# Search rounds counted on VectorE and ScalarE, fewer weight loads, and an earlier first batch

## The edit

Four edits come together.

1. **The rounds beside the experts count elsewhere.** VectorE adds up its hits while it marks them (`accum_out`): of all 768 keys for the first tried value, and of the first 384 for the second. ScalarE adds up the signs of all 768 for the third, and of the other 384 for the second. TensorE gets three short products (2 or 3 columns) in place of 20. The steps `take` and `all` are gone from the order lists. The own search keeps its form.
2. **Constants for this**, made by VectorE: 11 small memsets near the end of attention, and two 128 x 128 matrices in the own search's second round.
3. **Weight loads.** `W_up` is loaded once for its four experts; `W_down` and `b_down` lie in one array and come in one DMA.
4. **The start.** xT is loaded first, the taps in one DMA second, xr third. TensorE makes 10 products of 512 columns on a zeroed tile before anything else, and 16 more after the product for `wqkv` in the first batch.

```diff
-        ORDER2 = [("Q", "try0"), ("F", "x"), ("Q", "add0"), ("Q", "take0"), ("D", "down0"), ("Q", "all0"), ("I", "mask"),
-                  ("Q", "digit0"), ("Q", "try1"), ("D", "down1"), ("D", "down2"), ("I", "cnt"), ("D", "out"),
-                  ("Q", "add1"), ("I", "reach"), ("Q", "take1"), ("F", "up0"), ("Q", "all1"), ("Q", "digit1"),
...
+        ORDER2 = [("Q", "try0"), ("F", "x"), ("Q", "add0"), ("D", "down0"), ("I", "mask"), ("Q", "digit0"),
+                  ("Q", "try1"), ("D", "down1"), ("D", "down2"), ("I", "cnt"), ("D", "out"), ("Q", "add1"),
+                  ("I", "reach"), ("F", "up0"), ("Q", "digit1"), ("Q", "try2"), ("F", "up1"), ("I", "cum"), ("F", "up2"),
+                  ("Q", "add2"), ("I", "idx"), ("Q", "digit2"), ("Q", "end")]
...
             def load_x(b):
+                eng.dma_start(xT[:, b.par, :], x_cols[b.index(), :, :]).then_inc(x_in[b.par], 16)
+                if first(b):
+                    eng.dma_start(wc[:, :, :], tok_w).then_inc(S["wc_in"], 16)
                 eng.dma_start(xr[:, b.par, :, :], x_rows[b.index(), :, :, :]).then_inc(xr_in[b.par], 16)
...
-                    hold(eng, "up_ps", e.count(3, 3, back=4))
                     hold(eng, "dn_ps", e.count(1, 1, back=4))
...
+                    g = e.quarter()
+                    if e.k % GS == 0:
+                        eng.dma_start(wup[:, g % 4, :], w_up[g, :, :]).then_inc(wup_in[g % 4], 16)
+                    eng.dma_start(wdn[:, e.slot, :, :], w_down[e.index(), :, :].rearrange("(k p) d -> p k d", p=FC)
+                                  ).then_inc(wdn_in[e.slot], 16)
...
+            def count_signs(r):
+
+                need(eng, "third_done", r.done + 1)
+                need(eng, "total_ps", r.done)
+                eng.activation(tried_hits[2], r.keys(), ACT.Sign, scale=-1.0, bias=third[:, 2:3], accum_out=sign_counts[:, 1:2])
+                eng.activation(signs_spare[:, 0:KEYS - OWN_KEYS], r.keys()[:, OWN_KEYS:KEYS], ACT.Sign, scale=-1.0,
+                               bias=third[:, 1:2], accum_out=sign_counts[:, 0:1]).then_inc(S["signs_done"], 1)
...
+            eng.wait_ge(S["warm_done"], 1)
+            warm_up(10)
...
+                        warm_up(16)
...
+            def sum_counts(r):
+                p_three = p_total[:, 0:TRIED]
+                need(eng, "hits_done", (r.done + 1) * (TRIED - 1))
+                eng.matmul(p_three, same_expert_all[:, :], signed_half[:, :], start=True, stop=False, skip_group_check=True)
+                eng.matmul(p_three[:, 0:2], same_expert_all[:, :], hit_counts[:, :], start=False, stop=False, skip_group_check=True)
+                need(eng, "signs_done", r.done + 1)
+                eng.matmul(p_three[:, 1:3], half_expert_all[:, :], sign_counts[:, :], start=False, stop=True, skip_group_check=True
+                           ).then_inc(S["total_ps"], 1)
...
+            def count_three(r):
+
+                need(eng, "search_step", r.steps(0))
+                need(eng, "total_ps", r.done)
+                need(eng, "signs_done", r.done)
+                eng.tensor_tensor(third[:, :], ahead[:, :], gained[:, 0:1].to_broadcast([128, TRIED]), ALU.add
+                                  ).then_inc(S["third_done"], 1)
+                need(eng, "third_done", r.done + 1)
+                for i, n in enumerate((KEYS, OWN_KEYS)):
+                    eng.tensor_scalar(tried_hits[i][:, 0:n], r.keys()[:, 0:n], third[:, i:i + 1], None, ALU.is_ge, ALU.add,
+                                      accum_out=hit_counts[:, i:i + 1]).then_inc(S["hits_done"], 1)
+                move_base(r)
...
```

More of the change, by code:

```diff
@@ L72, in audio_tower_kernel @@
         ident = sb("ident", [128, 128])
+        warm = sb("warm", [128, 512], f16)
         cen = sb("cen", [128, 128])
@@ L162, in audio_tower_kernel @@
         half_keys = sb("half_keys", [128, EG], f16)
-        third = sb("third", [128, 1])
+        same_expert_all = sb("same_expert_all", [128, 128], f16)
+        half_expert_all = sb("half_expert_all", [128, 128], f16)
+        signed_half = sb("signed_half", [128, TRIED], f16)
+        hit_counts = sb("hit_counts", [128, 2], f16)
+        sign_counts = sb("sign_counts", [128, 2], f16)
+        digit_unit = sb("digit_unit", [128, LOW_ROUNDS, TRIED])
+        third = sb("third", [128, TRIED])
         ladder = sb("ladder", [128, TRIED])
@@ L225, in audio_tower_kernel @@
         xr_in = [sem("xr_in0"), sem("xr_in1")]
-        w_in = [sem(f"w_in{k}") for k in range(4)]
+        wup_in = [sem(f"wup_in{k}") for k in range(4)]
+        wdn_in = [sem(f"wdn_in{k}") for k in range(4)]
         x_got = [sem("x_got0"), sem("x_got1")]
@@ L792, in third_signs @@
                 need(eng, "bykey_ps", r.done)
[L793 removed]
+                eng.activation(tried_hits[2], r.keys(), ACT.Sign, scale=-1.0, bias=third[:, TRIED - 1:TRIED]
+                               ).then_inc(S["signs_done"], 1)
+            def count_signs(r):
[4 more added lines that the diff above has]
+                               bias=third[:, 1:2], accum_out=sign_counts[:, 0:1]).then_inc(S["signs_done"], 1)
             for n in range(ROUNDS):
@@ L818, in part2 @@
                     if r:
[L819 to L824, removed]
+                        count_signs(r)
                 if (stage, what) == ("I", "reach"):
@@ L833, in _, with warm_up @@
         def _(eng):
+            def warm_up(n):
+                for _ in range(n):
+                    eng.matmul(pst[:, :], warm[:, 0:128], warm[:, :], start=True, stop=True, skip_group_check=True)
+            eng.wait_ge(S["warm_done"], 1)
+            warm_up(10)
             eng.wait_ge(S["consts_pool"], FIRST_CONSTS)
@@ L1046, in part2 @@
                     keep_busy(10 if e.index() == 0 else (8, 6, 4, 1)[turns])
-                if stage == "Q" and what[:-1] in ("add", "all"):
+                if stage == "Q" and what[:-1] == "add":
                     r = Turn(e, int(what[-1])).round
-                    if r and what[:-1] == "add":
+                    if r:
                         if r.n == 0:
                             need(eng, "thr_done", e.m + 1)
+                            need(eng, "search_consts", 7 + LOW_ROUNDS * 2)
                         need(eng, "inside_done", e.count(1, 1, back=0 if int(what[-1]) >= 2 else 1))
-                        add_hits(r)
-                    if r and what[:-1] == "all":
-                        add_all(r)
+                        sum_counts(r)
                 if (stage, what) == ("Q", "end") and e.k == EG - 1:
@@ L1416, in try_three @@
                 need(eng, "signs_done", r.done)
-                eng.tensor_tensor(third[:, :], ahead[:, TRIED - 1:TRIED], gained[:, :], ALU.add).then_inc(S["third_done"], 1)
+                eng.tensor_tensor(third[:, TRIED - 1:TRIED], ahead[:, TRIED - 1:TRIED], gained[:, :], ALU.add
+                                  ).then_inc(S["third_done"], 1)
                 for i in range(TRIED - 1):
```

73 lines of the change are left out of this document (46 added, 27 removed), and 6 rows, old and new, of tables (EARLY2, ORDER2).

## The program it belongs to

```python
h = relu(tanh(conv9(x) * scale) + bias)      # scale: 1/norm of the 9-token window; 742 tokens, 128 features
h = h + linear_attention(layernorm(h))       # 8 heads with decay, state carried over the tokens
h = h + experts(layernorm(h))

# experts, over all 16*742 = 11872 tokens
Sm = softmax(xf @ W_router + b_router)        # 32 experts
G, idx = top_k(Sm.T, k=371)                   # each expert takes its 371 best tokens
up   = xf[idx] @ W_up[group]  + b_up          # 8 groups of 4 experts share one W_up: 128 x 341
out  = silu(up) @ W_down[expert] + b_down     # 341 x 128, one per expert
y.at[idx].add(G * out)
```

## Baseline

| | us |
|---|---|
| median of 3 runs | 937.34 |
| the profiled execution | 946.62 |
| its span, first to last instruction | 944.3 |
| TensorE busy in it | 805.4 (85%) |
| VectorE busy | 616.3 (65%) |
| ScalarE busy | 506.7 (54%) |
| GpSimd busy | 402.2 (43%) |
| granted TensorE clock, mean | 0.895 |

### Profiler output for the unedited kernel

One profiled execution on the slowest core, in us unless ns is written; L12 is line 12 of the kernel. 1 busy time (PEld: TensorE's weight loads), 2 busy tenths in 40 slices (PEclk: granted clock), 3 DMA queues, 4 the chain that ended last, 5 costly groups with the idle time before them and its releaser, 6 DMA issues. The chain is left out here.

```text
span 944.3 us, 24255 instructions
## 1 busy us (share of the span) xinstructions
PE 805.4 (85%) x8156; PEld 632.0 (67%) x8156; DVE 616.3 (65%) x2242; ACT 506.7 (54%) x1071; POOL 402.2 (43%) x434
## 2 busy tenths in 40 slices
PE   5899999999999999999985448889778887797881
PEld 4687778777887778877764336667566666576661
DVE  3568888898888988888885765646535554432320
ACT  2667768777687677776764534434334443322220
POOL 6122332223221232213322004755677666758884
PEclk9899999999999999999997558658879787889996
DMA  4001211212021120211111103323334333434432
GB/s 114 2 2 44 65 38 49 64 42 63 21 63 63 42 63 21 63 56 49 47 37 56 23 23 83 70 52 58 74 69 80 64 69 65 76 64 74 87 47 22
DMA packets 70503, 51.02 MB, mean 54 GB/s; under 512 B 10241, under 2 KB 66817, under 8 KB 70433
## 3 DMA queue, kind: packets, MB, share of 16 engines
q1 hardware_dynamic: 50976, 36.37, 13.2%
q0 software_dynamic: 19456, 13.74, 10.4%
HBM read 29.84 MB, written 20.23 MB: 53 GB/s over the span
## 5 line engine op out<-in xcount | busy, mean ns | idle before, releaser
L651 POOL DMA_INDIRECT out_dram<-tqk,idx x96 | 155.4, 1619 | 72.8 <-DVE tqk L1553 40.8
L641 POOL DMA_INDIRECT f<-token_rows,idx x96 | 97.0, 1010 | 59.4 <-issue 50.9
L868 PE MATMUL pa<-wc,xT 128*128 128x128 f32 x768 | 104.0, 280 | 7.2 <-DMA wc<-in_L_tok_kernel_dram 6.1
L589 POOL TENSOR_TENSOR wnorm<-wnorm,expo 128x6 f32<-128x6 f32 x16 | 21.2, 1322 | 204.8 <-DVE wnorm L1192 176.5
L868 PEld LDWEIGHTS pa<-wc,xT 128*128 128x128 f32 x768 | 95.9, 196 | 7.5 <-issue 7.5
L1080 PE MATMUL po<-qb 114*128 114x128 f32 (+1 forms) x576 | 86.3, 308 | 0.8 <-ACT qb L814 0.8
L935 PE MATMUL pst<-sv,kt 128*128 128x136 f32 x352 | 76.8, 300 | 7.9 <-DVE state L1293 7.2
L1080 PEld LDWEIGHTS po<-qb 114*128 114x128 f32 (+1 forms) x576 | 78.7, 214 | 1.5 <-issue 1.4
L935 PEld LDWEIGHTS pst<-sv,kt 128*128 128x128 f32 x352 | 55.4, 190 | 27.0 <-DVE state L1293 15.0
L1279 DVE TENSOR_TENSOR P<-scores,causal 128x512 f32<-128x512 f32 x96 | 65.9, 687 | 4.5 <-PE scores L922 2.6
L734 ACT ACTIVATE qb<-f,turn_of 128x384 f32<-128x384 f32 x128 | 67.8, 601 | 0.0
(11 more groups left out here) (245 smaller groups left out, 1925.2 us busy)
## 6 DMA issues: line engine op xcount, KB each, us to landing
token_rows<-row SPq DMA_DIRECT2D x16, 480.0 KB, 3.0
xT<-in_x_cols_dram SPq DMA_DIRECT2D x17, 388.0 KB, 3.5
out_dram<-h SPq DMA_DIRECT2D x16, 384.0 KB, 3.1
spare<-in_L_ffn_W_up_dram SPq DMA_DIRECT2D x32, 170.5 KB
qb<-in_L_ffn_W_down_dram SPq DMA_DIRECT2D x32, 114.0 KB
xr<-in_x_rows_dram SPq DMA_DIRECT2D x17, 192.0 KB, 2.9
qb<-in_L_ffn_W_down_dram SPq DMA_DIRECT2D x32, 56.5 KB
f<-token_rows,idx POOLq DMA_INDIRECT x96
```

Source lines behind the costliest of these rows:

```text
L641: eng.indirect_dma_start(out=xg[0:n, e.par, t, :], out_offset=None, in_=rows[:, :], in_offset=bass.IndirectOffsetOnAxis(ap=idx[0:n, e.slot ...
L651: eng.indirect_dma_start(out=out_rows, out_offset=bass.IndirectOffsetOnAxis(ap=idx[0:n, e.slot, t:t + 1], axis=0), in_=yw[0:n, e.par, t, : ...
L868: eng.matmul(dst, xT[:, b.par, a:a + C], wc[:, t, :], start=(t == 0), stop=False)
```

## Timing with the edit

The edit saved 2.8% of the run time.

The kernel after takes 909.97 us (median of 4 runs, 909.04 to 913.51), the kernel before beside it 937.0 (935.54 to 937.86). The ratio is 0.9715, 95% interval 0.968 to 0.975: faster by 27 us. The forecast was 909 us.

The account below looks back on a forecast made before the run. It took the experts as bounded by GpSimd's floor of 9.7 us an iteration plus waits behind held products. -5.0 + 0.4 - 7 - 19 = -30.6 us on the profiled 946.6; -28 on the median gives 909 us, range 893 to 937.

Parts of the forecast that it names:

- The start: Kernel's beginning: earlier convolution on a warm TensorE and products that keep the clock up, -5.0 us, between 0 and -6.5.
- Constants: Memsets near attention's end and two 128 x 128 operations in the own search: +0.4 us, between 0 and 1.
- Counting: Rounds beside the experts: VectorE's sums take 1.8 us, ScalarE's 1.9; a round's chain goes from 2.3 to about 2.7.
- Group 0: First expert group, three rounds an iteration: five iterations from 13.9 us to 12.4, -7 us.
- Groups 1 and 2: Middle expert groups, two rounds an iteration: 16 iterations from 11.6 us to 10.4, -19 us.
- The last group: Expert group without a search, near GpSimd's floor at 106.8 us: unchanged.
- Weight loads: SyncE's four issues an expert become one or two, 341 KB to 213: no gain of its own.
- The held products: Experts' rounds: results late after recorded products, 2.6 us each, 8 times; 21 us gone or turned into slack.
- the floor is reached: Rival: GpSimd never starves, groups 1 and 2 at 9.9 us an iteration, group 0 at 11.2; 897 us, chance 0.20.
- The counting chain takes the place: Rival: the rounds' counting replaces the products as limit, iterations stay at 11.5 us; 931 us, chance 0.19.
- The clock goes down with the work: Rival: TensorE, doing less in the experts, stays at half clock, 12.6 us an iteration; 948 us, slower, chance 0.11.

Follow-up runs that it names:

- e4: The kernel before with only the start's edit (taps in one DMA, new order of loads, 10 and 16 warm products); ratio 0.9946 to before.
- x5: The kernel after with 19 old products put back in every round beside the experts, their result unused; ratio 1.0142 to before.
- y1: The kernel after without the products that only keep TensorE busy ahead of each expert's transposes (the first expert's 10 stay); ratio 0.9665 to before, 909.7 us.
- x6: The kernel after with twice as many products that only keep TensorE busy ahead of an expert's transposes; ratio 0.9841 to before, 919.8 us.
- e3: The kernel before with only the new weight loads (w_up once for four experts, w_down with b_down in one DMA); ratio 0.9972 to before.
- z1: The kernel before with weights loaded for the first four experts alone, the other 28 computed with these; output not the model's; ratio 0.9971 to before.
- e2: The kernel before with only the counting rounds (accumulating hits and signs, three short products, new orders); ratio 0.979 to before.
- x8: The kernel after with one more, unused ScalarE pass of signs over 384 keys in every round; ratio 0.9847 to before.
- y2: The kernel before without the products that only keep TensorE busy ahead of the experts' transposes; ratio 1.0002 to before.
- e1: The kernel after with the old rounds (20 products, by_key copy, old orders) back in the experts, new start and weight loads kept; ratio 0.9866 to before.

## Review

### Why the prediction was right

The profiled execution fell by 33.1 us (forecast 30.6), the median by 27.0 (forecast 28). The path was right: the held products and the rounds' work went, and GpSimd waited less. That the sum came so close is in part luck, as terms that were off by 1 to 3 us cancelled. In the two profiled executions the start gives -2.5, the own search -0.2, the iterations up to the first scaled result -1.2, group 0 -6.9, groups 1 and 2 -22.3 and the tail +0.5, together -32.6 of the span. Step by step:

- **The start**, -5.0: -2.5 in the profiled execution and -3.6 between the means of all profiled kernels, so likely sized too high; e4's ratio, -5.1 us, has an interval that holds both. The convolution's parts were right: it begins at 5.24 (5.1 forecast), and eight records take 1.06 to 1.13 us. The stretch of the product with `wqkv` was not: 5.6 us became 5.0 in after (24.68 to 30.27, 21.70 to 26.72) and 4.2 in e4, where -1.4 was forecast.
- **Constants**, +0.4: the own search takes 38.2 us from `ahead` to its thresholds (520.67 to 558.84), before 38.4. Nothing to be seen.
- **Counting.** VectorE's upper bound was right for the single operation (1.01 and 0.61 us) and too high for the sequence, as the reads overlap: 1.56 us for 1.8. ScalarE 1.63 for 1.9. The sums start 1.90 us after the operation that makes the thresholds does (706.24 - 704.34; forecast 2.16), and the chain of a round is 2.71 (forecast 2.7): the counts were cheaper and the step from the products to the digit, 0.6 us, dearer, since VectorE had begun other work (`gcol` and `mask`). The accumulating form takes 1.01 us for 768 keys, where the plain form took 0.47. The page "SBUF — State Buffer" of the Trainium skill (section "Who interferes with whom") leaves it out of the operations that can enter VectorE's two-port modes and there contend with GpSimd; the longer time agrees. That GpSimd then waits less isn't shown by itself: its idle time put down to issue fell from 32.5 to 29.8 us, but from 620 to 850 us it is 38.1 in before and 38.0 in x5, which has the same accumulating form.
- **Group 0**, -7: 65.7 to 58.8 us, -6.9, but by luck. The forecast took all five iterations at 13.9 us, the one of the earlier trace rows, where the group's mean was 13.1, and put them at 12.4 after, where 11.8 came; from the mean the same 12.4 would have given -3.7.
- **Groups 1 and 2**, -19: 185.3 to 163.0 us, -22.3, with 10.2 us an iteration for the 10.4 taken.
- **The last group**, 0: +0.5. In all fourteen kernels it lies between 106.5 and 107.4 us, whatever the clock (y1, 0.886 over the whole; x6, 0.934). In the tail itself the clock was 0.80 in y1 and 0.93 in x6, and the times 107.0 and 106.8. That GpSimd's operations set it is the reading of the floor and not shown; no kernel here changed GpSimd.
- **Weight loads**, 0: e3 and z1.
- **The held products.** The forecast counted 21 us as gone without naming a cause and left open whether bytes alone did it. They went with the products (e2, x5); bytes of the weights are out (z1). The prediction's "in between TensorE has no record" is too strong: one product is on record until 822.39, and nothing from there to 826.14.

The rivals: *the floor is reached* asked for 9.9 us an iteration; 10.2 came, and x8 shows that ScalarE's work beside the rounds still costs time. *The counting chain takes the place*: x8 shows 45% of an added pass, not all, and only 0.09 us of it in the round's own chain. *The clock goes down with the work*: in groups 1 and 2 it went up, 0.83 to 0.92, and y1, as long as after at a lower clock, shows that lower would have cost nothing. "TensorE: Matmul & The Clock Gate" of the Trainium skill (Part 1) has activity release the clock; the start agrees (1.06 us for eight records behind the ten products, 2.05 without), but the fear that I drew from it for the experts had no price.

### What to carry to other kernels

When consumers start microseconds after the products they need are on record as ended, look at how many small products the engine gets there, and let VectorE and ScalarE sum with their accumulators, even where the operation itself takes twice as long. Products that only keep the clock up have to earn their place: measure the kernel without them, as here 0.81 and 0.92 of the clock took the same time. Count the iterations' floor first: here an estimate of 9.7 us an iteration, with 11.6 measured, told how much could be won at most. And compare an experiment's stage with several executions of the kernel before, as a single one can be the extreme: here it made the start's gain look 1.5 us larger.

### What the runs showed of the hardware

- TensorE's results can come 2 to over 4 us after their product's record, with no record of TensorE for most of that time. Among the lengths some repeat: 2.6 to 2.7 us for `by_key`, 4.05 to 4.12 five times in x5.
- It took more TensorE instructions to bring them (x5, x6) and the rounds' products gone to end them (e2, after), but y2, with other products taken away, kept most. What happens inside the engine stays open. The instruction packets that the DMA record lists could be a cause, but nothing here shows it: none of before's eight pairs of holds in groups 1 and 2 ends within 0.2 us of the end of one. No kernel here changed GpSimd's transfers, so they are untested too.
- Reading an accumulator is hidden in a sequence: VectorE's operation with its sum takes 1.01 us, and the next starts 0.94 us after its start; ScalarE's takes 0.94, with a read of 0.19 that the next one overlaps.
- Executions of this kernel differ by more than they did at first: before ran from 928 to 948 us over the four sets. A difference of 0.3% (e3, z1) isn't resolved in 10 to 12 runs, and that between e1 and its parts isn't settled.
